# The pair loop written out, and two gate and up chunks moved into the routing stage

## What was changed

- The expert stage has no loop: all 8 pairs are written out on every engine.
- The four slot rounds of the first half run one a step, at t = 11 to 14, in place of two in t = 15 and two in t = 16. `dispatch` of the first half is read back at t = 10 (was t = 12). They share one PSUM bank.
- Gate and up chunk 0 of the first unit are computed at the end of t = 15, chunk 1 at the end of t = 16, in banks that both stages now share. Their two Gelus and the first gated product stand at the end of the routing block, and `down_scales` for pair 0 at the end of t = 15.
- In the first half the four slot rounds of the second half, which had stood at c = 0 and c = 2 of both experts, now stand at the four chunks of expert 1.

```diff
+FIRST_SLOTS = B - 5
...
-        with eng.Fori(3, B - 4) as b:
+        with eng.Fori(3, FIRST_SLOTS - 1) as b:
...
-            if t == B - 4:
-                sp.wait_ge(disp_stored, 16 * (B - 5))
+            if t == FIRST_SLOTS - 1:
+                sp.wait_ge(disp_stored, 16 * BH)
                 sp.dma_start(keep["disp"][:, 0:BH], dispatch_dram[0, :, 0:BH]).then_inc(keep["disp_first"][0], 16)
...
+            if s == AT_RT["slots_lo"] and 0 < t - FIRST_SLOTS <= 4:
+                first_slots_lo(nc, dve, keep, bank_slots[:, :], t - FIRST_SLOTS - 1)
...
-            if t in (B - 1, B):
-                for r in range(2 * (t - B + 1), 2 * (t - B + 1) + 2):
-                    first_slots_lo(nc, dve, keep, mix_first[r % 2], r)
+            if t == B - 1:
+                down_scales(nc, dve, keep, 0)
 
         steps(dve, step)
+        dve.wait_ge(keep["up_done"], 1)
+        dve.wait_ge(keep["gelu_ready"], 1)
+        nc.vector.scalar_tensor_tensor(keep["gate_sb"][0][:], keep["up_bank"][:, :], keep["bu_s"][:, 0:1], keep["gate_sb"][0][:],
+                                       ALU.add, ALU.mult).then_inc(keep["hid_ready"], 1)
...
-                if t == B - 1 and g == 1 and s == AT_RT["combT_out"][1]:
-                    for r in (0, 1):
-                        first_slots_hi(nc, act, keep, mix_first[r], r)
+                if g == 1 and s == AT_RT["combT_out"][1] and 0 < t - FIRST_SLOTS <= 4:
+                    first_slots_hi(nc, act, keep, bank_slots[:, :], t - FIRST_SLOTS - 1)
...
         steps(act, step)
+        for c, bank in enumerate((keep["gate_bank"][:, :], logits[:, 0, :])):
+            act.wait_ge(keep["gate_done"], c + 1)
+            nc.scalar.activation(keep["gate_sb"][c][:], bank, ACT.Gelu, bias=bg_col(keep["bgu"], 0, 0, c),
+                                 scale=keep["un_gate"][:, 0:1]).then_inc(keep["gelu_ready"], 1)
...
+                if s == SLOTS_RT - 1 and 0 <= t - FIRST_SLOTS < 4:
+                    r = t - FIRST_SLOTS
+                    if r == 0:
+                        pe.wait_ge(keep["disp_first"][0], 16)
+                        pe.wait_ge(xn_kept, BH)
+                    else:
+                        pe.wait_ge(keep["sl_ready"], r)
+                    first_slots(nc, pe, keep, bank_slots[:, :], r)
+                if s == SLOTS_RT - 1 and t == B - 1:
+                    pe.wait_ge(keep["sl_ready"], 4)
+                    pe.wait_ge(keep["wl_ready"][0], 1)
+                    gate_up(nc, keep, keep["gate_bank"][:, :], keep["up_bank"][:, :], 0, 0, 0)
             if t == B:
-                for r in (2, 3):
-                    pe.wait_ge(keep["sl_ready"], r - 1)
-                    first_slots(nc, pe, keep, mix_first[r % 2], r)
+                gate_up(nc, keep, logits[:, 0, :], logits[:, 1, :], 0, 0, 1)
...
+def slot_chunks(first_half, e):
+
+    if first_half:
+        return range(FC) if e == 1 else ()
+    return range(0, FC, 2)
...
     def pairs(eng, step):
 
-        step(0, True, False)
-        with eng.Fori(1, E // 2 - 1) as pair:
-            step(pair, False, False)
-        step(E // 2 - 1, False, True)
+        for pair in range(E // 2):
+            step(pair, pair == 0, pair == E // 2 - 1)
...
-                        r = 2 * e + c // 2
-                        if c % 2 == 0 and nxt:
+                        r = c if first and h == 0 else 2 * e + c // 2
+                        if nxt and c in slot_chunks(first and h == 0, e):
```

More of the change, by code:

```diff
@@ L115 @@
 SLOTS_RT = 6
+FIRST_SLOTS = B - 5
 AT_RT = {
+    "slots_lo": 3,
     "lcopy": 0, "tokmax": 1, "e_comb": 2, "lT": (0, 2), "slotmax": (2, 4), "e_disp": (2, 2),
@@ L959, in psum @@
         return ctx.enter_context(nc.psum_tensor(name, shape, F32))
-    bank_x = psum("rt_x", [P, BANK])
-    logits = psum("rt_logits", [P, 2, BANK])
+    bank_x, bank_slots = keep["gate_bank"], keep["up_bank"]
+    logits = keep["second_banks"]
     lT_ps = psum("rt_lT", [P, 2, BANK])
     out_ps = psum("rt_out", [P, 2, BANK])
-    mix_first = [psum("rt_slots", [P, BANK])[:, :], logits[:, 0, :]]
     xnT_ps = bank_x[:, 0:2 * N].rearrange("p (c n) -> p c n", c=2)
@@ L991, in steps @@
             step(t, t)
-        with eng.Fori(3, B - 4) as b:
+        with eng.Fori(3, FIRST_SLOTS - 1) as b:
             step(b, 3)
-        for t in range(B - 4, B + 2):
+        for t in range(FIRST_SLOTS - 1, B + 2):
             step(t, t)
@@ L1183, in step @@
                 weights_hi(nc, act, keep, 0, 0)
-            if t == B:
-                for r in (2, 3):
-                    first_slots_hi(nc, act, keep, mix_first[r % 2], r)
         steps(act, step)
+        for c, bank in enumerate((keep["gate_bank"][:, :], logits[:, 0, :])):
+            act.wait_ge(keep["gate_done"], c + 1)
+            nc.scalar.activation(keep["gate_sb"][c][:], bank, ACT.Gelu, bias=bg_col(keep["bgu"], 0, 0, c),
+                                 scale=keep["un_gate"][:, 0:1]).then_inc(keep["gelu_ready"], 1)
     @block.tensor
@@ L1272, in expert_weights @@
         "slots_done": ctx.enter_context(nc.semaphore("slots_done")),
+        "second_banks": ctx.enter_context(nc.psum_tensor("second", [P, 2, BANK], F32)),
+        "gate_sb": [sb(f"gate_sb{i}", [P, ROWS], F32) for i in range(2)],
+        "gelu_ready": ctx.enter_context(nc.semaphore("gelu_ready")), "hid_ready": ctx.enter_context(nc.semaphore("hid_ready")),
+        "gate_bank": ctx.enter_context(nc.psum_tensor("gate0", [P, ROWS], F32)),
+        "up_bank": ctx.enter_context(nc.psum_tensor("up0", [P, ROWS], F32)),
+        "gate_done": ctx.enter_context(nc.semaphore("gate_done")), "up_done": ctx.enter_context(nc.semaphore("up_done")),
         "sh_ready": ctx.enter_context(nc.semaphore("sh_ready")), "sl_ready": ctx.enter_context(nc.semaphore("sl_ready")),
@@ L1287, in first_slots, with gate_up @@
     mm.then_inc(keep["slots_done"], 1)
+def gate_up(nc, keep, gate_bank, up_bank, e, h, c):
+    hi, lo, w_hi, w_lo = keep["slot_h"][h], keep["slot_l"][h], keep["wgu_h"][e], keep["wgu_l"][e]
+    for i, (bank, done) in enumerate(((gate_bank, keep["gate_done"]), (up_bank, keep["up_done"]))):
+        k = 0
+        for wt, st in ((w_hi, hi), (w_hi, lo), (w_lo, hi)):
+            for kc in range(2):
+                mm = nc.tensor.matmul(bank, wt[:, kc, i, c * P:(c + 1) * P], st[:, kc, e, :, :].rearrange("p b s -> p (b s)"),
+                                      start=(k == 0), stop=(k == 5))
+                k += 1
+        mm.then_inc(done, 1)
 def first_slots_hi(nc, act, keep, mix, r):
@@ L1492, in psum @@
         return ctx.enter_context(nc.psum_tensor(name, shape, F32))
-    gate_ps = [psum(f"gate{i}", [P, ROWS]) for i in range(2)]
-    up_ps = [psum(f"up{i}", [P, ROWS]) for i in range(2)]
+    gate_ps = [keep["gate_bank"][:, :], keep["second_banks"][:, 0, :]]
+    up_ps = [keep["up_bank"][:, :], keep["second_banks"][:, 1, :]]
     down_ps = [psum(f"down{i}", [P, 2, D]) for i in range(2)]
@@ L1506, in expert_phase @@
     slot_h, slot_l = keep["slot_h"], keep["slot_l"]
-    gate = [sb(f"gate_sb{i}", [P, ROWS], F32) for i in range(2)]
+    gate = keep["gate_sb"]
     hid_h, hid_l = sb("hid_h", [P, FC, ROWS], F16), sb("hid_l", [P, FC, ROWS], F16)
@@ L1513, in expert_phase @@
     slots_done, sh_ready, sl_ready = keep["slots_done"], keep["sh_ready"], keep["sl_ready"]
-    gate_done, up_done, gelu_ready, hid_ready = sem("gate_done"), sem("up_done"), sem("gelu_ready"), sem("hid_ready")
+    gate_done, up_done, gelu_ready, hid_ready = (keep[n] for n in ("gate_done", "up_done", "gelu_ready", "hid_ready"))
     hidh_ready, hidl_ready = sem("hidh_ready"), sem("hidl_ready")
@@ L1631, in step @@
                     ex = 2 * pair + e
-                    if first and h == 0 and e == 0:
-                        down_scales(nc, dve, keep, 0)
                     for c in range(FC):
[L1636 to L1639, removed]
-                        r = 2 * e + c // 2
-                        if c % 2 == 0 and nxt:
+                        if not (first and h == 0 and e == 0 and c == 0):
+                            dve.wait_ge(up_done, FC * u + c + 1)
+                            dve.wait_ge(gelu_ready, FC * u + c + 1)
+                            nc.vector.scalar_tensor_tensor(gate[c % 2][:], up_ps[c % 2], keep["bu_s"][:, bass.ds(FC * ex + c, 1)], gate[c % 2][:],
+                                                           ALU.add, ALU.mult).then_inc(hid_ready, 1)
+                        r = c if first and h == 0 else 2 * e + c // 2
+                        if nxt and c in slot_chunks(first and h == 0, e):
                             dve.wait_ge(slots_done, 4 * (hs + 1) + r + 1)
@@ L1710, in step @@
                     for c in range(FC):
-                        act.wait_ge(gate_done, FC * u + c + 1)
                         if not (first and h == 0 and e == 0 and c < 2):
+                            act.wait_ge(gate_done, FC * u + c + 1)
                             act.wait_ge(hidl_ready, FC * u + c - 1)
```

(14 more changed lines are left out.)

## What the kernel has to compute

```python
x = _layernorm(x, norm_g, norm_b)
se = _layernorm(slot_embeds, slot_g, slot_b) * scale
logits = jnp.einsum('bnd,esd->bnes', x, se)
dispatch = jax.nn.softmax(logits, axis=1)
combine = jax.nn.softmax(logits.reshape(x.shape[0], x.shape[1], -1), axis=-1)
slots = jnp.einsum('bnd,bnes->besd', x, dispatch)
gate = jax.nn.gelu(jnp.einsum('besd,edf->besf', slots, Wg) + bg[None, :, None, :], approximate=False)
up = jnp.einsum('besd,edf->besf', slots, Wu) + bu[None, :, None, :]
eout = jnp.einsum('besf,efo->beso', gate * up, Wd) + bd[None, :, None, :]
eout = eout.reshape(eout.shape[0], -1, eout.shape[-1])
return jnp.einsum('bns,bso->bno', combine, eout)
```

## The kernel as it stood

| what | value |
|---|---|
| time, median of 3 | 1125.4 us (1123.4 to 1130.36) |
| time of the profiled execution | 1128.22 us |
| its span | 1126.5 us |
| PE busy | 1025.8 us, 91% |
| DVE busy | 800.5 us, 71% |
| ACT busy | 602.5 us, 53% |
| chain that ended last: PE, issue, DVE, DMA | 56%, 3%, 3%, 3% |

### One profiled run, no edit

One profiled execution on the slowest core, in us unless ns is written; L12 is line 12 of the kernel. 1 busy time (PEld: TensorE's weight loads), 2 busy tenths in 40 slices (PEclk: granted clock), 3 DMA queues, 4 the chain that ended last, 5 costly groups with the idle time before them and its releaser, 6 DMA issues.

```text
span 1126.5 us, 23121 instructions
## 1 busy us (share of the span) xinstructions
PE 1025.8 (91%) x7216; PEld 694.0 (62%) x7216; DVE 800.5 (71%) x1425; ACT 602.5 (53%) x1084; POOL 332.5 (30%) x349
## 2 busy tenths in 40 slices
PE   5688899999987888779999999999999999999996
PEld 3466777777753444455666666666666666666664
DVE  4547677777775888747777777787777777877754
ACT  2367687787853888755353434443544434444431
POOL 5258676767764543311001010010010010100000
PEclk8889999999997999989999999999999999999999
DMA  7858786867741544454235226153343261351123
GB/s 206 183 128 134 158 153 150 161 158 140 161 128 53 158 98 106 112 160 137 49 69 162 48 63 178 28 143 97 82 118 91 65 166 41 82 158 35 36 59 85
DMA packets 122125, 127.90 MB, mean 114 GB/s; under 512 B 49556, under 2 KB 110472, under 8 KB 122072
## 3 DMA queue, kind: packets, MB, share of 16 engines
q1 hardware_dynamic: 108016, 85.51, 34.3%
q0 software_dynamic: 10896, 40.61, 12.3%
q10 hardware_dynamic: 3160, 1.11, 0.6%
HBM read 80.22 MB, written 29.96 MB: 98 GB/s over the span
## 4 chain that ended last, share of the span: by engine, by line
PE 56%; issue 3%; DVE 3%; DMA 3%; POOL 1%; ACT 1%; DVEq 0%; POOLq 0%; ACTq 0%; SPq 0%
PE down L1816 15%; PE gate L1776 14%; PE up L1776 14%; PE mix L1756 5%; PE mix L1749 5%; PE rt_logits L1231 2%; DMA dispatch<-dispT 1%; DMA combine<-combT 1%; DVE dispT L1085 1%; ACT e_disp L1167 0%; POOL rt_rs L1047 0%; POOL rt_rs L1040 0%; DMA disp<-dispatch 0%; PE rt_out L1216 0%; DVE rt_st L1102 0%
## 5 line engine op out<-in xcount | busy, mean ns | idle before, releaser
L424 POOL TENSOR_TENSOR p_l<-p_f,p_h 121x800 f16<-121x800 f32 (+1 forms) x96 | 163.7, 1720 | 81.3 <-ACT p_h L708 80.6
L1715 ACT ACTIVATE gate_sb<-gate,bgu,un_gate 128x512 f32<-128x512 f32 x128 | 99.2, 775 | 158.9 <-PE gate L1776 158.2
L531 DVE TENSOR_REDUCE head_max<-at_rows 100x2 f32<-100x722 f32 x124 | 112.9, 910 | 73.3 <-PE at_rows L786 71.5
L1732 ACT ACTIVATE hid_h<-gate_sb,hid_scale 128x512 f16<-128x512 f32 x128 | 91.9, 718 | 101.6 <-DVE gate_sb L1638 101.6
L1816 PE MATMUL down<-wd_h,hid_h 128*128 128x256 f16 x512 | 139.4, 272 | 3.1 <-DVE hid_l L1650 2.7
L1816 PE MATMUL down<-wd_h,hid_l 128*128 128x256 f16 x512 | 139.5, 272 | 0.0
L1816 PE MATMUL down<-wd_l,hid_h 128*128 128x256 f16 x512 | 139.5, 272 | 0.0
L1638 DVE SCALAR_TENSOR_TENSOR gate_sb<-up,bu_s,gate_sb 128x512 f32<-128x512 f32 x128 | 95.8, 749 | 46.8 <-PE up L1776 44.5
L1650 DVE SCALAR_TENSOR_TENSOR hid_l<-gate_sb,hid_scale,hid_h 128x512 f16<-128x512 f32 x128 | 96.2, 752 | 23.7 <-ACT hid_h L1732 19.6
L1330 POOL DMA_DIRECT2D bd<-in_bd x16 | 8.9, 558 | 303.7 <-DVE eo L1672 303.7
L703 ACT ACTIVATE p_f<-at_cols 121x800 f32<-121x800 f32 (+1 forms) x96 | 79.7, 830 | 29.5 <-PE at_cols L808 28.5
(11 more groups left out here) (199 smaller groups left out, 2202.2 us busy)
## 6 DMA issues: line engine op xcount, KB each, us to landing
eo_pair<-eo SPq DMA_DIRECT2D x128, 128.0 KB, 2.4
k_parts<-kq_n SPq DMA_DIRECT2D x16, 724.0 KB, 3.7
kt<-k_parts SPq DMA_DIRECT2D x32, 362.0 KB
wgu<-in_Wg POOLq DMA_DIRECT2D x16, 512.0 KB, 4.6
wgu<-in_Wu POOLq DMA_DIRECT2D x16, 512.0 KB, 6.0
wd<-in_Wd POOLq DMA_DIRECT2D x16, 512.0 KB, 6.2
combine<-combT SPq DMA_DIRECT2D x16, 400.0 KB, 4.2
dispatch<-dispT SPq DMA_DIRECT2D x16, 400.0 KB
```

The source lines that it names most:

```text
L424: nc.gpsimd.tensor_tensor(p_l[i][0:kn, :, 0:N], p_f[i][0:kn], p_h[i][0:kn, :, 0:N], ALU.subtract).then_inc(p_low, 1)
L531: nc.vector.tensor_reduce(head_max[:, :, r], bank[0:N, :, 0:S], AX.X, ALU.max).then_inc(max_ready, 1)
L1715: nc.scalar.activation(gate[c % 2][:], gate_ps[c % 2][:], ACT.Gelu, bias=bg_col(bgu, pair, e, c), scale=keep["un_gate"][:, bass.ds(ex, 1)] ...
L1732: nc.scalar.activation(hid_h[:, c, :], gate[c % 2][:], ACT.Copy, scale=keep["hid_scale"][:, bass.ds(ex, 1)]).then_inc(hidh_ready, 1)
```

## Measured

The edit saved 1.0% of the run time.

The changed kernel takes 1115.64 us (median of 5 runs, 1114.48 to 1118.73). The kernel before, measured again beside it, has a median of 1128.21 us over 5 runs (1123.4 to 1130.36). The ratio is 0.9896, 95% interval 0.9871 to 0.9921: 11.7 us of 1128, between 8.9 and 14.6. The two profiled executions have spans of 1126.5 and 1113.3 us.

What follows compares the result with a forecast made beforehand. The prediction took TensorE to bound the expert stage, with idle time open only between 484 us and the second unit. It summed 6.9 - 2.2 - 0.5 = 4.2 us gained, so 1121.2 us, range 1116 to 1127.

Steps and rivals of the forecast that it cites:

- Where the gain lies: Between 484 us and the second unit: last down matmuls start at 511, second unit at 514.3, 6.9 us sooner.
- The end of the routing block: With chunks 0 and 1 in the waits at t = 15 and 16, it ends at about 497.5 instead of 499.6.
- The vector chain of the first unit: Last down matmuls wait for chained vector work, about 13.5 us from the block's start; most of 10 us lost again.
- Slot rounds moved into the second unit: Two slot rounds now stand in the expert stage's second unit and cost 2.2 us.
- What the added work costs in the routing steps: At t = 11 to 14, slot rounds fit TensorE's 1.20 us waits; extra ScalarE and VectorE work costs 0.5 us in all.
- The loop: Expert stage: writing the loop out gives nothing, as TensorE is busy for 76.94 of 77 us a pair.
- The risk it named: Fetching straight code costs TensorE 1.92 us at seven pair borders, 13.4 us, so 1134.6 us; slower by over 1%: 0.08.

## Looking back

### Why the prediction was right in its direction and too small in its size

The forecast was a gain of 4.2 us, to 1121.2 us in a range of 1116 to 1127. Measured were 1115.64 us and a gain of 11.7 us. The direction and the place were right, the size was off by a factor of almost three, and the median lies just below the range. As a gain on the 1125.4 us that the forecast started from, the range ended at 9.4 us; the interval of the measured gain goes from 8.9 to 14.6.

The main cause of the gain is that the first two gate and up chunks, with their Gelus and the first gated product, run in TensorE's waits at the end of routing. With them alone put back in the expert block, the kernel took 1121.75 us: 6.3 us of the 11.7 were lost (2.8 to 9.8 with the uncertainty), and in its trace the time from routing step t = 16 to the second unit is 6.5 us longer.

**Where the gain lies.** The forecast put 6.9 us between 484 us, near the end of routing, and the second unit. Of 12.0 us in the traces, 7.9 lie between step t = 16 and the second unit. Right, and 1.0 us more than forecast.

**The end of the routing block.** It was forecast to come 2.1 us sooner, at 497.5. From the last `disp_n` transposes to the first matmul of the expert block it went from 6.65 to 4.25 us, so 2.4 us sooner by itself. But the block began at 492.24, because the steps ahead of it were shorter too.

**The vector chain of the first unit.** Forecast: 13.5 us from the block's start to the last down matmuls, so that most of the head start is lost again. Measured: 12.9 us, from 492.24 to 505.13, with 2.79 us of idle time ahead of them. The mechanism was right, the closeness partly luck: with the durations of the trace before, the operations that the forecast listed (two down-weight passes, three gated products, three Gelus, four splits, a weight pass of 2.0 us) add up to 11.9 us if a split is one operation and to 14.9 if it is ScalarE's and VectorE's together, and not to 13.5.

**Slot rounds moved into the second unit.** Forecast as +2.2 us for two rounds of 1.1, the duration of one as the trace shows it. That unit went from 18.3 to 19.7 us, +1.4, so a round added 0.7 us.

**What the added work costs in the routing steps: the step that failed.** The forecast put +0.5 us there, for ScalarE's and VectorE's work on the slot rounds. The trace has -3.4 us between steps t = 9 and t = 16. TensorE's part was right: a slot round of 1.06 us made its stretch with the old wait only 0.2 us longer (2.45 us, was 2.24). What was missed is the kernel's own read of `dispatch` at t = 12. SyncE issued it only after the last store had landed, the next `combine` store went behind it, ScalarE waited 3.44 us for that store and TensorE 2.66 us for ScalarE, and the logits then took 5.37 us in place of 3.68 at a lower clock: that step took 11.8 us in place of 7.6. The change reads at t = 10 with a wait for stores that landed long before, and the changed kernel with only the two chunks put back has 3.2 us of the 3.4 too. The read still costs something: the step in which it is issued and the next take 16.6 us together in the changed kernel, and 16.6 to 16.8 in the three other kernels with the read at t = 10, where two undisturbed steps take 15.2 and the same two of the kernel before 19.4. So these steps account for 2.9 of the 3.4 us; where the other 0.5 lies was not tested. With only the wait of the old kernel made earlier, it took 1123.24 us, 4.3 us less (2.6 to 6.0), of which its one trace shows 1.1 us in that step; the rest is open. The long wait stood in the trace before as one line, the logits with 2.66 us of idle time, and the forecast had no term for it.

**The clock.** The forecast had no term for it. In the kernel before, the granted clock was 0.79 in the last 16 us of routing and 0.66 in the first 5 us of the expert block. With the two chunks in routing it stays 1.00 from 480 to 509 us. With them put back, chunk 0 ran at 0.50, and the 5 us of the last down matmuls at 0.66. These down matmuls took 4.94 us in place of 3.27, a loss that the kernel before does not have; so 1.7 of the 6.6 us by which its second unit starts later are the clock's there, and 4.9 the start of the down matmuls.

**How the miss adds up.** The traces gained 12.0 us and the forecast 4.2. Of the 7.8 us between them, 3.9 lie in the routing steps, 1.0 from step t = 16 to the second unit, 0.8 in the second unit, 1.8 behind it, and the rest ahead of step t = 9.

**The loop.** Forecast as nothing, from a busy share of 76.94 in 77 us. It was 1.8 us in the two traces, 0.3 us a pair; with the loop written out alone the kernel took 1125.45 us against 1126.18, within its uncertainty. A busy share counts modelled durations that overlap. The distance between equal events shows it, 77.0 us for a pair against 76.7, and the trace before had it already: its full units ahead of the loop and behind it take 19.17 to 19.19 us, those in the loop 19.20 and 19.30. With straight code on VectorE alone the units take 19.18 us too, so it is VectorE's loop and not TensorE's that made the 0.3 us.

**The risk it named.** The forecast's strongest way to be slower was that straight code must be fetched, with a wait of 1.92 us for TensorE at each of seven pair borders, 13.4 us. More was fetched (49 and 37 instruction packets in two queues, where it was 29 and 24), but no such wait appeared: the first units behind the borders take 19.17 or 19.18 us as the others do, one of them 19.36. The opposite is so: the loop is what can cost a fetch. With the loop kept and all else changed, the kernel took 1161.43 us, 46 us more than without it. The cause is the place of VectorE's loop code, which the change moves by 48 instructions, 59 more in routing and 11 fewer in the first pair: the kernel before with 48 idle instructions ahead of that loop took 1169.32 us, 41 us more than before. It has the same five stalls, 5.9 and 2.5 us on average at the start of a turn, and 27 more instruction packets, 51 for 24. With straight code on VectorE alone the time is 1116.01 us and the packets are 32. So writing out the loop earns little over the old kernel, but without it the rest of the change would have been a loss of 35 us.

The Trainium skill, page "Runtime: NRT & Kernel Launch", section "Instruction fetch mechanics", states that "A taken branch whose target isn't in the current 2-page window forces a DMA fetch of the target page before execution can continue". These traces agree, with 51 packets in place of 24 in the queue that grows when VectorE's code does.

### What to carry to other kernels

When a change adds instructions ahead of a hardware loop, the loop's time can change though no line of it did; look for idle time with no releaser at the first instruction of each turn, and for more instruction packets, before blaming the data flow. Work that is ready early is best put into waits of the bottleneck engine, and it can pay twice where the engine's clock had fallen in them. And look at a queue that carries both stores and a read: which store the read waits for, and who waits for the store behind it.

### What the runs showed of the hardware

- VectorE's pair loop, of 262 instructions a turn, ran without a stall at one place in its program and, 48 instructions further, stalled 5.9 and 2.5 us in each of five turns. With TensorE's waits and its lower clock after them, a turn cost 8.2 us more there (628.0 against 587.0 us, over five) and 8.9 in the changed kernel (629.6 against 585.2). Only this one shift was tried, so where the limit lies is open.
- TensorE's loop, of 520 instructions a turn, cost nothing that shows: 1116.01 us with it and 1115.64 without.
- Slot rounds of 8 matmuls have a duration of 1.05 us in the traces, but two more of them made a unit only 1.4 us longer.
- After the same 2.79 us of idle time the down matmuls ran at full clock in the changed kernel and, from the seventh on, at half clock with the two chunks put back (0.42 us each in place of 0.27), where chunk 0 had run at 0.50 some 15 us earlier. The idle time alone doesn't decide it.
- In the changed kernel the logits at 442.27 us, in the step with the read, ran at half clock (5.37 us). With straight code on VectorE alone the same logits took 3.68 us, but the next ones waited 1.66 us for ScalarE. The step with the read and the next took 16.6 and 16.7 us together.
